# A four-part graph network on one core: words, scatter, first loads and the sum between layers moved or reshaped

**Profiler page.** How to read it: one execution, slowest core, us unless ns; L and a number is a source line. 1 busy time by engine, 2 the same in 40 slices (tenths; PEclk the granted TensorE clock), 3 DMA queues, 4 the chain that set the end, 5 groups by cost and what they waited for, 6 DMA issues and landing times. The chain is left out here.

```text
span 9744.2 us, 129339 instructions
## 1 busy us (share of the span) xinstructions
PE 5419.7 (56%) x28962; PEld 4374.2 (45%) x28963; DVE 4361.8 (45%) x13513; ACT 2637.4 (27%) x7476; POOL 4660.9 (48%) x4878
## 2 busy tenths in 40 slices
PE   4303555555555565555655555444444455886888
PEld 3202444444444444444444444322222234776887
DVE  7502444424444344444344443344444454444544
ACT  0101222232222232222322222223333333443111
POOL 1564444544554444545445444155555544554554
PEclk8556777767777777777677776566666666887888
DMA  4202222211222122222122121122222213222222
GB/s 158 78 1 56 60 62 58 62 48 58 59 62 61 45 65 62 59 61 62 49 60 62 58 59 50 30 95 72 70 70 71 73 50 94 64 65 58 69 70 60
DMA packets 404676, 615.62 MB, mean 63 GB/s; under 512 B 213466, under 2 KB 255993, under 8 KB 403884
## 3 DMA queue, kind: packets, MB, share of 16 engines
q0 software_dynamic: 169952, 363.29, 12.9%
q1 hardware_dynamic: 211126, 200.20, 7.2%
q10 hardware_dynamic: 23130, 47.29, 1.5%
HBM read 528.32 MB, written 82.09 MB: 63 GB/s over the span
## 5 line engine op out<-in xcount | busy, mean ns | idle before, releaser
L1973 POOL DMA_INDIRECT rows<-table_d,meta x2432 | 2313.8, 951 | 1651.0 <-issue 763.6
L2037 PE MATMUL ps_total<-weighted_rows,ident 128*128 128x129 f32 (+1 forms) x6464 | 1599.7, 411 | 1442.6 <-issue 974.7
L2037 PEld LDWEIGHTS ps_total<-weighted_rows,ident 128*128 128x128 f32 x6464 | 1278.7, 265 | 1800.3 <-issue 1689.0
L2373 DVE SCALAR_TENSOR_TENSOR prod<-rows,q_rows 128x129 f32<-128x129 f32 x2432 | 694.4, 294 | 1485.8 <-issue 1347.2
L1973 POOL DMA_INDIRECT rows<-pairs_d,meta x800 | 771.8, 965 | 721.0 <-DVE once_weighted L2433 456.2
L2073 PE MATMUL dense_sums<-x_rows,dense_power_t 128*128 128x129 f32 x3528 | 622.6, 330 | 684.3 <-issue 308.3
L2073 PEld LDWEIGHTS dense_sums<-x_rows,dense_power_t 128*128 128x128 f32 x3528 | 557.5, 239 | 729.1 <-issue 646.3
L2159 ACT COPY dense_power_t<-dense_turned 128x512 f32<-128x512 f32 x504 | 265.7, 527 | 2226.3 <-PE dense_turned L2064 878.9
L2141 ACT ACTIVATE weighted_rows<-rows,power 128x129 f32<-128x129 f32 x2432 | 729.4, 389 | 4.9
L2197 ACT ACTIVATE weighted_rows<-once_weighted,of_relation 128x136 f32<-128x136 f32 x1600 | 487.9, 393 | 472.6 <-DVE once_weighted L2433 443.0
L1532 POOL DMA_INDIRECT tile_rows<-table_d,tile_halves x441 | 417.3, 946 | 390.9 <-PE tile_sums L1783 258.6
(11 more groups left out here) (700 smaller groups left out, 9645.9 us busy)
## 6 DMA issues: line engine op xcount, KB each, us to landing
dense_masked<-dense_masks_d SPq DMA_DIRECT2D x252, 448.0 KB
rows<-table_d,meta POOLq DMA_INDIRECT x2432
dense_masks_d<-unmasked ACTq DMA_DIRECT2D x9, 3136.0 KB
src_store<-near_window_d SPq DMA_DIRECT2D x50, 384.0 KB
near_window<-near_window_d SPq DMA_DIRECT2D x48, 384.0 KB
rows<-pairs_d,meta POOLq DMA_INDIRECT x800
tile_rows<-table_d,tile_halves POOLq DMA_INDIRECT x441
tile_rows<-made_d,tile_halves POOLq DMA_INDIRECT x441
```

The lines of the kernel that those rows point to most:

```text
L1973: pool.indirect_dma_start(rows[q][:, j, 0:width], None, table_d, bass.IndirectOffsetOnAxis(meta[q][:, j, number:number + 1], 0)).then_inc( ...
L2037: mm = pe.matmul(total[:, q, ds(part, 1), 0:W].rearrange("p a w -> p (a w)"), k.ident[:], wide[:, j % WS, :], start=False, stop=True, skip ...
L2373: own(dve.scalar_tensor_tensor(prod[:, j % 2, :], rows[q][:, j, :], -1.0, query, ALU.mult, ALU.mult, accum_out=score[:, j, :]))
```

**Starting point.**

| | before |
|---|---|
| median of three runs | 9779.45 us |
| profiled execution, its own time | 9745.72 us |
| its span | 9744.2 us |
| mean granted TensorE clock | 0.721 of full speed |
| PE busy | 5419.7 us (56%) |
| PE weight loads busy | 4374.2 us (45%) |
| DVE busy | 4361.8 us (45%) |
| ACT busy | 2637.4 us (27%) |
| POOL busy | 4660.9 us (48%) |
| first edge pass and turn, 842 to 2140 us: PE / DVE / ACT / POOL | 750 / 585 / 381 / 626 us |

**Task.**

```python
h = x @ Wn + bn
for l in range(4):
    Q = h @ WQ[l] + bQ[l]
    K = h @ WK[l] + bK[l]
    V = h @ WV[l] + bV[l]
    scores = jnp.sum(Q[dst] * K[src], axis=-1) * scale
    seg_max = jax.ops.segment_max(scores, dst, num_segments=n)
    e = jnp.exp(scores - seg_max[dst])
    seg_sum = jax.ops.segment_sum(e, dst, num_segments=n)
    attn = e / seg_sum[dst]
    messages = jax.ops.segment_sum(attn[:, None] * V[src], dst, num_segments=n)
    out = messages @ WO[l] + bO[l]
    h = _layernorm(h + out, ln_g[l], ln_b[l])
return h @ Wout + bout
```

**Change tried.**

1. In the dense pairs, TensorE reads the `words` of q = 0 after the part's first unit (u = 0 or 4) and no longer at u = 2 or 6. The clearing of the sums is split off and stays where the columns are added.
2. POOL's scatter of the sort goes from behind column 3 of q = 1 to behind column 15.
3. VectorE takes the dense sums of unit 1 at column 1 of q = 1 and not at column 4.
4. At the start of a pass ScalarE waits for the first group's numbers before it starts the two loads of the table; the loads of the layer's weights go from ScalarE's start to the end of SP's program.
5. In the turn between layers, h and the bias term are each added for four tiles by one product of 512 columns. For that, `marks` and the new `add4` are spread over partitions 0, 32, 64 and 96 (four tiles' rows, a block-diagonal right side), cleared by POOL and filled by nine transfers.

```diff
                                 for u in MASKS_OF[part][q]:
                                     mask(d, u)
                     turns(sp, body)
+                    if fetch is not None:
+                        fetch_layer(sp, m, k, *fetch)
...
-                                if sorting and (q, j) == (1, 3):
+                                if sorting and (q, j) == (1, S - 1):
                                     pool.wait_ge(m["evicted"], i + 1)
...
                         pe.sem_inc(read[q], 1)
-
+                        return loaded
+
+                    def clear_sums(i, q):
                         pe.wait_ge(m["sum_taken"], i * 2 + (q + 1))
                         clear(q)
-                        return loaded
 
                     def add_columns(i, q, loaded, columns):
+                        if columns[0] == 0:
+                            clear_sums(i, q)
...
                                 if u in (0, 4):
                                     count_earlier(i)
+                                    loaded = load_words(i, 0)
                                 if u == 2:
-                                    add_columns(i, 0, load_words(i, 0), range(S))
+                                    add_columns(i, 0, loaded, range(S))
                                 if u == UNITS - 1:
-                                    loaded = load_words(i, 0)
                                     add_columns(i, 0, loaded, range(S // 2))
...
                     if mode == "attend":
+                        act.wait_ge(listed[0], 48)
                         for h, (t0, t1) in enumerate(((0, 24), (24, T))):
                             act.dma_start(k.x1[:, t0:t1, 0:P], table_d[t0 * P:t1 * P].rearrange("(t p) c -> p t c", p=P)
                                           ).then_inc(m[f"x_loaded{h}"], 16)
-                    if fetch is not None:
-                        fetch_layer(act, m, k, *fetch)
...
-TAKE_AT = ((0, 0, 14), (0, 1, 4), (0, 1, 12), (1, 0, 3), (1, 0, 13), (1, 1, 2), (1, 1, 10))
+TAKE_AT = ((0, 0, 14), (0, 1, 1), (0, 1, 12), (1, 0, 3), (1, 0, 13), (1, 1, 2), (1, 1, 10))
...
+BROWS = 32 * (GB - 1) + 2
...
-                sp.dma_start(k.marks[0:2], k.marks_d.rearrange("r (t p) -> r t p", p=P)).then_inc(m["marked"], 16)
+                sp.wait_ge(m["unmarked"], 2)
+                of_group = k.marks_d[:, 0:(NGB - 1) * GB * P].rearrange("r (g j p) -> r j g p", j=GB, p=P)
+                for j in range(GB):
+                    sp.dma_start(k.marks[32 * j:32 * j + 2, 0:NGB - 1, :], of_group[:, j]).then_inc(m["marked"], 16)
+                    sp.dma_start(add4[32 * j + 1:32 * j + 2, j, :], I["L0_gnn_bO"][ds(l, 1)]).then_inc(m["marked"], 16)
+                sp.dma_start(k.marks[0:2, NGB - 1, :], k.marks_d[:, (NGB - 1) * GB * P:NPAD]).then_inc(m["marked"], 16)
...
-                        for j, t in enumerate(group_tiles(g)):
-                            o = sum_ps[g % 2][:, j, :]
-                            pe.matmul(o, k.ident[:], k.h[:, t, :], start=True, stop=False)
-                            pe.matmul(o, k.marks[0:2, t, :], k.add2[0:2], start=False, stop=False)
-                            mm = pe.matmul(o, at[g % 2][:, j, :], wvo[:], start=False, stop=True)
+                        n = len(group_tiles(g))
+                        pe.matmul(sum_ps[g % 2][:, 0:n, :], k.ident[:], k.h[:, g * GB:g * GB + n, :], start=True, stop=False,
+                                  skip_group_check=True)
+                        pe.matmul(sum_ps[g % 2][:, 0:n, :], k.marks[0:BROWS, g, :], add4[0:BROWS, 0:n, :], start=False, stop=False,
+                                  skip_group_check=True)
+                        for j in range(n):
+                            mm = pe.matmul(sum_ps[g % 2][:, j, :], at[g % 2][:, j, :], wvo[:], start=False, stop=True, skip_group_check=True)
...
+                for j in range(GB - 1):
+                    if j == 0:
+                        dve.wait_ge(m["unmarked"], 2)
+                    own(dve.tensor_copy(add4[32 * j:32 * j + 1, j, :], w_ps[32 * j:32 * j + 1, 3, :]))
+                own.wait()
+                dve.tensor_copy(add4[BROWS - 2:BROWS - 1, GB - 1, :], w_ps[BROWS - 2:BROWS - 1, 3, :]).then_inc(m["raw"], 1)
...
+                    pool.memset(add4[:], 0.0).then_inc(m["unmarked"], 1)
+                    pool.memset(k.marks[:, 0:NGB, :], 0.0).then_inc(m["unmarked"], 1)
```

More of the change, by code:

```diff
@@ L2690, with fetch_layer @@
 GB = 4
-FETCHED = {False: 10, True: 8}
+FETCHED = {False: 9, True: 7}
 NGB = -(-T // GB)
+BROWS = 32 * (GB - 1) + 2
 def group_tiles(g):
     return range(g * GB, min(g * GB + GB, T))
-def fetch_layer(act, m, k, I, l, last):
+def fetch_layer(sp, m, k, I, l, last):
     def matrix(n, j):
@@ L2706, in column, with layer_turn @@
         return I[f"L0_gnn_{n}"][ds(j, 1)].rearrange("a (p n) -> (a p) n", n=1)
[L2708 to L2711, removed]
+    sp.dma_start(k.raw["WV"][:], matrix("WV", l)).then_inc(m["fetched"], 16)
+    sp.dma_start(k.raw["WO"][:], matrix("WO", l)).then_inc(m["fetched"], 16)
+    sp.dma_start(k.bv[:], column("bV", l), allow_slow_non_contiguous=True).then_inc(m["fetched"], 16)
     for n, o in (("ln_g", k.gb), ("ln_b", k.bb)):
-        act.dma_start(o[:], I[f"L0_gnn_{n}"][ds(l, 1)].rearrange("a n -> (a n)").partition_broadcast(P)).then_inc(m["fetched"], 16)
+        sp.dma_start(o[:], I[f"L0_gnn_{n}"][ds(l, 1)].rearrange("a n -> (a n)").partition_broadcast(P)).then_inc(m["fetched"], 16)
     if last:
-        act.dma_start(k.w1[:], I["L0_gnn_Wout"]).then_inc(m["fetched"], 16)
-        act.dma_start(k.b1[:], row(I["L0_gnn_bout"])).then_inc(m["fetched"], 16)
+        sp.dma_start(k.w1[:], I["L0_gnn_Wout"]).then_inc(m["fetched"], 16)
+        sp.dma_start(k.b1[:], row(I["L0_gnn_bout"])).then_inc(m["fetched"], 16)
         return
[L2718 to L2724, removed]
+    sp.dma_start(k.raw["WQ"][:], matrix("WQ", l + 1)).then_inc(m["fetched"], 16)
+    sp.dma_start(k.raw["WK"][:], matrix("WK", l + 1)).then_inc(m["fetched"], 16)
+    sp.dma_start(k.bq[:], column("bQ", l + 1), allow_slow_non_contiguous=True).then_inc(m["fetched"], 16)
+    sp.dma_start(k.bk[:], column("bK", l + 1), allow_slow_non_contiguous=True).then_inc(m["fetched"], 16)
+def layer_turn(nc, k, I, l, last):
+    x_d = I["x"]
     made = ["WV"] if last else ["WV", "WQ", "WK"]
@@ L2730, in layer_turn @@
                                "summed_ps", "stat", "rooted", "scale", "normed", "stored", "rows_ps", "rows", "out_ps", "out_taken",
-                               "scattered", "marked"] + [f"kept{g}" for g in range(NGB if last else 0)])
+                               "scattered", "marked", "unmarked"] + [f"kept{g}" for g in range(NGB if last else 0)])
         wt = {n: buf(nc, s, f"wt_{n}", [P, P + 1]) for n in made}
         wvo = buf(nc, s, "wvo", [P, P])
+        add4 = buf(nc, s, "lt_add", [P, GB, P])
         wz = buf(nc, s, "wz", [P, P + 1])
@@ L2765, in _ @@
                     pe.transpose(w_ps[:, r, :], k.raw[n][:], k.ident[:])
-                pe.matmul(w_ps[0:1, 3, :], k.bv[:], k.raw["WO"][:], start=True, stop=True).then_inc(m["raw_ps"], 1)
-                pe.wait_ge(m["raw"], 2)
+                pe.matmul(w_ps[0:BROWS, 3, :], k.bv[:].to_broadcast([P, BROWS]), k.raw["WO"][:], start=True, stop=True).then_inc(m["raw_ps"], 1)
+                pe.wait_ge(m["raw"], 1)
                 pe.matmul(made_ps[:, 0, :], wt["WV"][:, 0:P], k.raw["WO"][:], start=True, stop=True).then_inc(m["made_ps"], 1)
@@ L2797, in _ @@
                             pe.wait_ge(m["made"], 1)
-                            pe.wait_ge(m["marked"], 16)
+                            pe.wait_ge(m["marked"], 16 * (2 * GB + 1))
+                            pe.wait_ge(m["raw"], 2)
                         if g >= 2:
                             pe.wait_ge(m["normed"], g - 1)
-                        for j, t in enumerate(group_tiles(g)):
-                            o = sum_ps[g % 2][:, j, :]
-                            pe.matmul(o, k.ident[:], k.h[:, t, :], start=True, stop=False)
-                            pe.matmul(o, k.marks[0:2, t, :], k.add2[0:2], start=False, stop=False)
-                            mm = pe.matmul(o, at[g % 2][:, j, :], wvo[:], start=False, stop=True)
+                        n = len(group_tiles(g))
[5 more added lines that the diff above has]
+                            mm = pe.matmul(sum_ps[g % 2][:, j, :], at[g % 2][:, j, :], wvo[:], start=False, stop=True, skip_group_check=True)
                         mm.then_inc(m["summed_ps"], 1)
@@ L2884, in _ @@
                 dve.tensor_copy(wt["WV"][:, 0:P], w_ps[:, 0, :]).then_inc(m["raw"], 1)
-                dve.tensor_copy(k.add2[0:1], w_ps[0:1, 3, :]).then_inc(m["raw"], 1)
+                for j in range(GB - 1):
[4 more added lines that the diff above has]
+                dve.tensor_copy(add4[BROWS - 2:BROWS - 1, GB - 1, :], w_ps[BROWS - 2:BROWS - 1, 3, :]).then_inc(m["raw"], 1)
                 dve.wait_ge(m["made_ps"], 1)
@@ L3380, in _ @@
```

(6 more changed lines are left out.)

**Predicted.** TensorE was taken to bound the sums in the turns, and POOL not to bound the dense pairs. Gains of 45 us (turns), 30 (dense pairs) and 5 (pass starts) summed to 80 us: 9700 us, range 9520 to 9840 us.

**After the run.** New time over old: 1.0339, so slower.

The change makes the kernel slower: 10105.63 us, the median of eight runs (10085.95 to 10132.90), against 9776.15 us for eight runs of the kernel before beside them (9758.36 to 9786.35). The ratio is 1.0339, with a 95% interval of 1.0325 to 1.0354.

A forecast was written before the change was run, and what follows sets the result against it.

The forecast's parts named there:

- The step that failed: Dense pairs: POOL, with about 40 us of gathers in 62 us, is not the bound; most of its 749.6 us wait is slack.
- The other side: Dense pairs: unbroken gathers starve instruction streams, 5 us every second pair, 180 us, about 9880 us; slower by over 0.2%: 0.19.
- The turns between layers: Four turns: wide products save about 1.2 us for each of 13 groups, 16 us a turn; about 45 us gained in all.
- The product of 512 columns: Turns: two of three products become one each of 512 columns, 1.91 us at the slow clock, 3.8 us a group.
- The forecast 4 us for clearing and transfers ahead of the first sum: Each turn: the clearing and nine short transfers ahead of the first sum give back some 4 us of the 16 us.
- The earlier words, the earlier take of a dense sum and the pass's start: Dense pairs, 30 us gained, with TensorE and ScalarE waits about 3 us shorter every second pair; starts of passes, 5 us.

**Why the prediction was wrong.**

It forecast a small gain, 9700 us, and the kernel took 10105.63 us. The main cause is that the scatter of the sort, with POOL's wait in front of it, was moved behind a pair's last gather. With that move undone and the rest of the change kept, the kernel took 9742.83 us, 0.9985 of the kernel before (0.9968 to 1.0003); with that move alone it took 10364.14 us, 1.0642 of it.

**The step that failed** read "POOL is not the bound there, though, with about 40 us of gathers in a pair of 62 us, so most of this is slack". With 11 of a pair's 32 gathers left out, the passes fell by 1.19 us for each gather, and POOL issues one every 1.25 us, so the gathers were on the path. The other 22 us of a pair were POOL's waits for engines that get on less while it issues: in the dense pairs of the kernel before, TensorE was busy for 47% of POOL's issuing and 71% of its waits, ScalarE for 26 and 33%. So a wait of POOL was not slack: it was time in which the others caught up. Taking the scatter's wait away (749.6 to 437.3 us) moved it to the wait for ScalarE to free a row buffer (293.8 to 950.0 us). Keeping the wait where it was and moving the scatter alone gave 9766.42 us, so the wait is what the change lost.

How a wait helps shows when POOL's issuing in the dense pairs is cut into slices of 2.5 us from the start of each unbroken stretch. In the kernel after, TensorE is busy for 96, 69 and 51% of the first three slices, and for at most 22% of any from 15 us on; in the kernel before it is 68, 74 and 75%, and again at most 22% from 15 us on. With the early wait POOL's issuing there came in 187 stretches of two issues or more, and without it in 131 longer ones, so more of the same 2.94 ms lay in the poor part.

**The other side was named but underpriced.** The prediction's way to a slower kernel was that unbroken gathers hold up the other engines, by 5 us in every second dense pair, 180 us in all, and its range ended at 9840 us, below the 9880 us that this would give. The passes lost 375.7 us. From one pair's first gather to the next pair's, the first pair of a dense tile grew by 3.7 us (67.3 to 71.0) and the second by 7.3 us (59.8 to 67.1). About the right length, then, but in all pairs and not in half of them.

**The turns between layers** were forecast to gain 45 us and gained 57.0 us in the trace. The mechanism was right: from the first group's sums to the last group's the first turn took 73.5 us and not 85.8 us, 1.0 us less for each step from group to group, where 1.2 us was forecast. That the size came out was in part luck. The product of 512 columns was priced at 1.91 us, at the lower of TensorE's two clock levels (1.2 GHz). Eight of the twelve took 1.02 to 1.10 us, at a granted clock of 1.00 (2.4 GHz), and four 1.88 to 2.05 us, at 0.50 to 0.55; TensorE had stood idle just before three of these. A step took 3.7 to 9.9 us, where it had taken 9.2 to 10.7 us at a granted clock of 0.50 and 5.6 to 6.0 us at 1.00. The forecast 4 us for clearing and transfers ahead of the first sum did not show: it came 6.6 us into the turn and had come at 6.5 us. The last turn, in which POOL scatters no rows, gained most (25.9 us); that the scatters hold the other three back was not tried.

**The earlier words, the earlier take of a dense sum and the pass's start** were forecast to gain 35 us. With the scatter back in its place the passes took 46.5 us more than before, 12 us each, by one trace of either kernel. Of the start this much is seen: there the first dense query was ready 4 to 5 us earlier, at 42 to 43 us into each later pass and not 46 to 47. With the whole change it was ready at 57 us. Which of the other parts costs the rest was not tried one by one. They are worth something beside a late scatter: it cost 604 us without them and about 345 us (3.54% by the two ratios) with them, and POOL's wait for the groups' numbers was 1539.6 us without them and 620.1 us with them.

What holds the other engines while POOL issues stays open. It is no slower work: ScalarE's copies of 512 columns took 0.59 us whether POOL issued or not, and only their starts came late. It is not the bytes: with 16 of 128 rows in twelve of the gathers, 31% fewer bytes on the gathers' queue, the kernel still took 10111.84 us. Nor is it a dependency: at a pass's start engines that need no gathered row were done 5.7 to 6.6 us after POOL's last gather, whether that was the 20th, 26th or 32nd, and in the last of these cases the table that they do need had landed 22 us before that gather was issued. The number of gather packets and POOL's issuing as such were not separated. A late supply of instructions is a candidate only: the traces do not show which engine's instructions a packet brought, and 64 of the instruction queue's packets were recorded from 850 to 2100 us both with full and with thin gathers. None at all was recorded from 2234 to 2300 us, at the start of the second pass after the change, where ScalarE's waits grew to 7.8 us, and that speaks against it there. The Trainium skill (Runtime: NRT & Kernel Launch, Instruction fetch mechanics) says that each engine fetches its instructions by its own DMA queue and that a taken branch to a target not at hand stalls it until the target page has come; no run here shows that this is what happened.

Nor is it settled why a wait of POOL behind column 9 of the second group serves as well as one behind column 3 (9726.28 against 9766.42 us) when one behind column 15 costs 3.4%. The count of unbroken stretches in the dense pairs goes with the time: 189 and 180 with these two waits, 131 with the wait behind column 15, and 110 in the slowest kernel, with the scatter moved alone (10364.14 us). A wait behind the last gather seldom adds a break, for POOL stops there for the next group anyway. That the count of breaks is the cause is argued, not shown.

**What to carry to other kernels.**

Before calling an engine's wait slack, check whether the other engines work during its busy stretches, over all of them and not in one: if their busy share there is well below that in its waits, part of the two adds up, and a wait that is taken away comes back elsewhere. Leaving out some of a suspect's work tells in one run whether it is on the path (here 1.19 us came back for each 1.25 us of issue). And move the parts of a change one at a time: the turns with the wide products gained 57 us, and one moved condition beside them lost some 345.

**What the hardware showed that was not expected.**

ScalarE, VectorE and TensorE get on less and less while POOL issues indirect gathers one after the other: in the dense pairs after the change TensorE was busy for 96% of the first 2.5 us of such a stretch and for at most 22% of the time from 15 us on, with the DMA engines at 0.24 busy at most in one such pair. The instructions take as long as ever (ScalarE's copy 0.59 us); their starts are late, by up to 7.8 us at a pass's start with everything they need at hand. A wait of 10.4 us on POOL in each dense pair, in front of twelve gathers, was worth more to the kernel than the gathers being early: with the whole change, which lacks it, the kernel is 3.4% slower, and with the wait alone put back 0.2%.
